# Attention scores from two float32r halves, two heads at a time in the two halves of the array

**Profile.** The page is one execution under the profiler, slowest core; times in us unless marked ns, Lnnn a source line. Parts: engine busy times, 40 slices in busy tenths (PEclk is TensorE's granted clock), DMA queues, the critical chain, the costliest instruction groups (busy, mean ns, idle before and its releaser), DMA issues.

```text
span 1784.1 us, 33037 instructions
## 1 busy us (share of the span) xinstructions
PE 1629.4 (91%) x10748; PEld 699.7 (39%) x10748; DVE 1277.3 (72%) x2701; ACT 934.2 (52%) x1136; POOL 258.6 (14%) x313
## 2 busy tenths in 40 slices
PE   3578999999999999999997888699999999999788
PEld 1332333333333333333332545234444444444365
DVE  3759888878888788888841587778878868887132
ACT  2301656656666566666676332036656655656643
POOL 2449980000000000000001233100000000000011
PEclk8655999999999999999998999679999999999899
DMA  8332130000000000000000011200101101100001
GB/s 208 106 114 88 55 105 28 28 30 28 22 19 19 28 28 28 28 28 1 2 2 18 19 44 54 102 32 37 47 30 41 43 30 44 40 29 2 1 18 30
DMA packets 37196, 73.87 MB, mean 41 GB/s; under 512 B 7216, under 2 KB 28848, under 8 KB 32096
## 3 DMA queue, kind: packets, MB, share of 16 engines
q1 hardware_dynamic: 34240, 61.71, 10.0%
q0 software_dynamic: 2784, 9.96, 1.7%
HBM read 56.19 MB, written 14.68 MB: 40 GB/s over the span
## 4 chain that ended last, share of the span: by engine, by line
PE 78%; DVE 9%; issue 4%; SPq 3%; POOL 2%; ACT 2%; DMA 1%; DVEq 0%; POOLq 0%; ACTq 0%
PE PS L813 22%; PE PS L829 21%; PE PS L794 20%; DVE MX L934 4%; PE PS L798 3%; PE PS L308 3%; PE PS L834 3%; PE PS L843 2%; DVE WORK L572 2%; PE PS L347 1%; PE PS L293 1%; SPq L671 1%; PE PS L312 1%; SPq L1093 1%; POOL RS L501 1%
## 5 line engine op out<-in xcount | busy, mean ns | idle before, releaser
L934 DVE TENSOR_REDUCE MX<-PS 128x1 f32<-128x512 f32 (+3 forms) x1792 | 1037.3, 628 | 257.9 <-PE PS L834 158.3
L883 ACT ACTIVATE WORK<-PS 128x1024 f32<-128x1024 f32 (+3 forms) x896 | 793.3, 932 | 569.5 <-PE PS L798 401.2
L829 PE MATMUL PS<-KA,QA 96*128 96x512 bf16 (+3 forms) x1792 | 622.9, 381 | 20.3 <-SPq L1006 10.5
L794 PE MATMUL PS<-QA,KA 99*128 99x512 bf16 (+3 forms) x1792 | 522.2, 360 | 17.2 <-issue 12.9
L813 PE MATMUL PS<-WORK,VR 128*9 128x512 f32 (+3 forms) x3584 | 432.4, 555 | 0.5 <-ACT WORK L883 0.5
L829 PEld LDWEIGHTS PS<-KA,QA 96*128 96x128 bf16 x1792 | 166.9, 99 | 512.5 <-DVE MX L934 372.0
L794 PEld LDWEIGHTS PS<-QA,KA 99*128 99x128 bf16 x1792 | 168.5, 99 | 169.4 <-ACT WORK L883 37.6
L973 POOL COPY VR<-V 128x288 f32 (+1 forms) x32 | 13.4, 428 | 955.5 <-PE PS L813 937.0
L1034 POOL TENSOR_TENSOR WORK<-WORK 128x256 f32<-128x256 f32 (+1 forms) x156 | 125.7, 833 | 13.2 <-DMA WORK<-in_up_w 7.2
L834 PE MATMUL PS<-DIST,IDB 128*128 128x128 bf16 x512 | 117.3, 229 | 0.0
L834 PE MATMUL PS<-MASK,IDB 128*128 128x128 bf16 x512 | 113.7, 230 | 0.0
(11 more groups left out here) (81 smaller groups left out, 965.9 us busy)
## 6 DMA issues: line engine op xcount, KB each, us to landing
QA<-qs SPq DMA_DIRECT2D x96, 192.0 KB
KA<-ks SPq DMA_DIRECT2D x32, 576.0 KB
qs<-SPL SPq DMA_DIRECT2D x16, 384.0 KB, 2.6
ks<-SPL SPq DMA_DIRECT2D x16, 384.0 KB, 2.6
WORK<-in_up_w POOLq DMA_DIRECT2D x9, 512.0 KB, 8.2
WORK<-in_down_w POOLq DMA_DIRECT2D x9, 512.0 KB, 4.1
X<-in_x SPq DMA_DIRECT2D x4, 512.0 KB, 7.5
out<-X SPq DMA_DIRECT2D x8, 256.0 KB, 2.3
```

Source lines behind the costliest of these rows:

```text
L794: mm = pe.matmul(PS[:, 2 * pair + hh, lo:CH], KA[:, g, h, kb * P:(kb + 1) * P], QA[:, g, h, qc * CH + lo:(qc + 1) * CH], start=True, stop= ...
L829: mm = pe.matmul(bank_[:, 0:width], QA[0:R_MAX, g, h, qt * P:(qt + 1) * P], KA[0:R_MAX, g, h, half * CH:half * CH + width], start=True, st ...
L883: nc.scalar.activation(PR[:, 2 * ((g * ns + s) % 2) + pair, :, lo:CH], PS[:, 2 * pair:2 * pair + 2, lo:CH], ACT.Exp).then_inc(a.exp_done, 1)
L934: nc.vector.tensor_reduce(MX[:, item[1] % 2, h * KT + qt, half:half + 1], bank_[:, 0:width], AX_X, ALU.max).then_inc(a.sm_free, 1)
```

**Timings so far.**

| quantity | value |
|---|---|
| time, median of 3 runs (lowest to highest) | 1785.44 us (1785.26 to 1791.96) |
| span of the profiled execution | 1784.1 us |
| the three executions timed | 1791.96, 1785.44, 1785.26 us |
| TensorE (PE) busy | 1629.4 us, 91% |
| VectorE (DVE) busy | 1277.3 us, 72% |
| ScalarE (ACT) busy | 934.2 us, 52% |
| GpSimd (POOL) busy | 258.6 us, 14% |

**Task.**

```python
x = x + attn_a(layernorm(x))   # full softmax attention, scores + ALiBi: -|i-j| * 0.5**h
x = x + ffn(layernorm(x))      # 128->512, butterfly, gelu, butterfly, 512->128
x = x + attn_b(layernorm(x))   # causal attention, low-rank projections, rotary on half of a head
x = x + ffn(layernorm(x))
# both attentions: att = softmax(scores); y = (att @ v) @ W
```

**Change tried.**

- Queries and keys become two parts in float32r (`SPLIT = 2`), the first rounded by the write, the second the difference: 32 contraction rows in place of 72. With the maximum's and the bias' rows a head takes 50 rows at most and lies in partitions 0 to 63 or 64 to 127, so that two heads' products go to the upper and the lower half of the array.
- A piece now covers two heads: two banks, and one `tensor_reduce` over both. Two such slots of two banks are used in turn.
- Scores go through a ring of three banks, and ScalarE takes the exponential of one bank at a time.
- Diagonal blocks are added by four bfloat16 products of 64 rows for two heads.
- The values are read from `V`; GpSimd's copies (`VR`) are gone. The maxima are split in two parts by three operations in place of five.
- The loops over the batches are unrolled. The order on TensorE between two steps is scores, half of the pieces, scores, the other half, weighted values. `LEAD` and `ROWS_LAG` count double pieces: 10 and 4 in place of 28 and 9.

```diff
-SPLIT = 3
+SPLIT = 2
-LEAD = 28
-ROWS_LAG = 9
+LEAD = 10
+ROWS_LAG = 4
-SIDES = 3
+SCORE_BANKS = 3
+MAX_SLOTS = 2
-        QA = sb("QA", [R_ALL, G, HG, T], BF16)
-        KA = sb("KA", [R_ALL, G, HG, T], BF16)
+        QA = sb("QA", [P, G, 2, T], F32R)
+        KA = sb("KA", [P, G, 2, T], F32R)
...
+        def score_bank(n):
+            return n % SCORE_BANKS
+        def side_banks(k):
+            first = SCORE_BANKS + 2 * (k % MAX_SLOTS)
+            return PS[:, first:first + 2, :]
+        def head_rows(e, n, first=0):
+            return slice(HALF_ROWS * e + first, HALF_ROWS * e + first + n)
...
-            batch(0)
-            with e.Fori(1, B) as it:
+            for it in range(B):
                 batch(it)
...
-                nc.vector.tensor_tensor(r, q, SPL[:, j, qk, 0, :], ALU.subtract).then_inc(c.split_step[j], 1)
-                nc.vector.tensor_copy(SPL[:, j, qk, 1, :], r).then_inc(c.split_step[j], 1)
+                nc.vector.tensor_copy(SPL[:, j, qk, 0, :], q32[j][qk]).then_inc(c.split_step[j], 1)
...
-                if m is not None:
-                    pe.wait_ge(a.exp_done, m)
-                for hh in range(2):
-                    mm = pe.matmul(PS[:, 2 * pair + hh, lo:CH], KA[:, g, h, kb * P:(kb + 1) * P],
-                                   QA[:, g, h, qc * CH + lo:(qc + 1) * CH], start=True, stop=not has)
-                    if has:
-                        mm = pe.matmul(PS[:, 2 * pair + hh, diagonal:diagonal + P], IDB[:, :], block, ...)
-                mm.then_inc(a.st_full, 1)
+                for e in range(2):
+                    n = 4 * t + 2 * pair + e
+                    if n >= SCORE_BANKS:
+                        pe.wait_ge(a.exp_done, n - SCORE_BANKS + 1)
+                    rows = head_rows(e, a.rows)
+                    mm = pe.matmul(PS[:, score_bank(n), lo:CH], KA[rows, g, pair, kb * P:(kb + 1) * P],
+                                   QA[rows, g, pair, qc * CH + lo:(qc + 1) * CH], start=True, stop=not has)
+                    if not has:
+                        mm.then_inc(a.score_full, 1)
+                if has:
+                    for mm in diagonal_blocks(...):
+                        mm.then_inc(a.score_full, 1)
+            def diagonal_blocks(to, block):
+                for f in range(2):
+                    last = [pe.matmul(to[e], HALVES[head_rows(e, HALF_ROWS), f, :],
+                                      block[head_rows(e, HALF_ROWS), f, :], start=False, stop=f == 1)
+                            for e in range(2)]
+                return last
...
-                    mm = pe.matmul(bank_[:, 0:width], QA[0:R_MAX, g, h, qt * P:(qt + 1) * P],
-                                   KA[0:R_MAX, g, h, half * CH:half * CH + width], ...)
+                    for e in range(2):
+                        rows = head_rows(e, a.max_rows)
+                        mm = pe.matmul(banks[:, e, 0:width], QA[rows, g, pair, qt * P:(qt + 1) * P],
+                                       KA[rows, g, pair, half * CH:half * CH + width], ...)
...
+            for t in range(total):
+                todo = a.side[t]
+                cut = (len(todo) + 1) // 2
+                if t + 1 < total:
+                    scores(t + 1, 0)
+                for x in todo[:cut]:
+                    side(*x)
+                if t + 1 < total:
+                    scores(t + 1, 1)
+                for x in todo[cut:]:
+                    side(*x)
+                weighted(t)
...
-                nc.scalar.activation(PR[:, 2 * ((g * ns + s) % 2) + pair, :, lo:CH],
-                                     PS[:, 2 * pair:2 * pair + 2, lo:CH], ACT.Exp).then_inc(a.exp_done, 1)
+                for i in range(4):
+                    n = 4 * t + i
+                    act.wait_ge(a.score_full, n + 1)
+                    if i == 0 and t >= 2:
+                        act.wait_ge(a.pv_done, t - 1)
+                    nc.scalar.activation(PR[:, t % 2, i, lo:CH], PS[:, score_bank(n), lo:CH],
+                                         ACT.Exp).then_inc(a.exp_done, 1)
...
-                    nc.vector.tensor_reduce(MX[:, item[1] % 2, h * KT + qt, half:half + 1], bank_[:, 0:width],
-                                            AX_X, ALU.max).then_inc(a.sm_free, 1)
+                    nc.vector.tensor_reduce(to, banks[:, :, 0:width], AX_X, ALU.max).then_inc(a.side_free, 1)
```

More of the change, by code:

```diff
@@ L40 @@
 F32 = mybir.dt.float32
+F32R = mybir.dt.float32r
 BF16 = mybir.dt.bfloat16
@@ L55, in attention_plan @@
                 steps.append((qc, kb, lo))
-    for h in range(HG):
+    for pair in range(2):
         for qt in range(KT):
@@ L620, in slot @@
                     stats(*first, 0)
[L621 to L625, removed]
+                if third and c.project == 1:
+                    project(*third, 0)
                 if first:
@@ L694, in __init__, with plan @@
                 self.ot_turned = sem(f"{n}_ot_turned")
-                self.sm_full = sem(f"{n}_sm_full")
-                self.sm_free = sem(f"{n}_sm_free")
+                self.side_full = sem(f"{n}_side_full")
+                self.side_free = sem(f"{n}_side_free")
                 self.parts = sem(f"{n}_parts")
                 self.dchain = sem(f"{n}_dchain")
[L701 to L723, removed]
+                self.plan()
+            def plan(self):
                 n = len(self.pieces)
+                weight = [(CH - lo) + LATENCY for _, _, lo in self.steps]
                 cost = [self.pieces[(i + LEAD) % n][3] + 64 for i in range(n)]
-                weight = [(CH - lo) * 2 + (256 if 0 <= kb * P - qc * CH < CH else 0) + LATENCY
-                          for qc, kb, lo in self.steps]
                 quota, i, spent, done = [], 0, 0, 0
@@ L739, in shares @@
                 quota[-1] += n - i
[L740 to L750, removed]
-                half = next(i for i, (qc, _, _) in enumerate(self.steps) if qc == 1)
[L752 to L764, removed]
-        AA, AB = Attention(0), Attention(1)
[L768 to L772, removed]
@@ L774, in unit_of, with pieces @@
-        def unit_of(it, g):
-            return (it, g) if g < G else (it + 1, g - G)
+                def pieces(first, count):
+                    for p in range(first, first + count):
+                        if p < n * self.units:
+                            yield ("piece", p // n, p % n)
+                        if p % n == ROWS_LAG - 1 and 0 < p // n <= self.units:
+                            yield ("rows", p // n - 1, 0)
+                half = next(i for i, (qc, _, _) in enumerate(self.steps) if qc == 1)
@@ new lines, in plan @@
+                side = {-1: list(pieces(0, n + LEAD))}
+                for u in range(self.units):
+                    for s in range(self.ns):
+                        items = list(pieces((u + 1) * n + LEAD + sum(quota[:s]), quota[s]))
+                        if s == half + 2:
+                            items.append(("out", u, 0))
+                        if u and s == 2:
+                            items.append(("out", u - 1, 1))
+                        side[u * self.ns + s] = items
+                side[self.units * self.ns] = [("out", self.units - 1, 1)]
@@ L779, in attention_pe, with scores @@
+                k = 0
+                self.side = {}
+                for t in range(-1, self.units * self.ns + 1):
+                    self.side[t] = []
+                    for item in side[t]:
+                        self.side[t].append((k, item))
+                        k += 1
+        AA, AB = Attention(0), Attention(1)
         def attention_pe(pe, a):
             ns = a.ns
-            def scores(it, g, s, pair, m):
-                b, g = unit_of(it, g)
+            def diagonal_blocks(to, block):
[4 more added lines that the diff above has]
+                return last
+            def scores(t, pair):
+                u, s = divmod(t, ns)
@@ L800, in scores @@
-                mm.then_inc(a.st_full, 1)
-            def weighted(it, g, s):
-                qc, kb, lo = a.steps[s]
-                t = it * (G * ns) + (g * ns + s)
-                if s == 0:
-                    pe.wait_ge(a.values, it * G + (g + 1))
-                if kb == 0:
-                    pe.wait_ge(a.ot_free, it * (G * NC) + (NC * g + qc + 1))
-                pe.wait_ge(a.exp_done, t * 2 + 2)
+                    pe.wait_ge(a.maxed[g], (u // G + 1) * 64)
+                diagonal = kb * P - qc * CH
@@ new lines, in scores @@
+                has = 0 <= diagonal < CH
+                for e in range(2):
[7 more added lines that the diff above has]
+                        mm.then_inc(a.score_full, 1)
@@ new lines, in scores, with weighted @@
+                if has:
+                    block = DIST[:, g, pair, :, :] if a.layer == 0 else MASK[:, 0, :, :]
+                    for mm in diagonal_blocks([PS[:, score_bank(4 * t + 2 * pair + e), diagonal:diagonal + P]
+                                               for e in range(2)], block):
```

(191 more changed lines are left out.)

214 lines of the change are left out of this document (87 added, 127 removed).

**Effect.** Slower: a run takes 19.6% more time than it did.

The changed kernel takes 2140.54 us (median of 4 runs, 2125.93 to 2143.80), the kernel before 1785.35 us in the same comparison: 1.1965 times as long, 95% interval 1.1918 to 1.2012. The profiled execution took 2141.78 us, its span is 2139.7 us.

The account below looks back on a forecast made before the run. TensorE was taken as fullest at 2.75 us a step, joined with VectorE and ScalarE to 2.85 us; savings of 77 us, 77 us, about 15 us and a few for copies gave 1610 us, range 1490 to 1720 us.

Parts of the forecast that it names:

- Two heads side by side halve the products, from 2.6 to 1.3 us a step: First attention stage, TensorE: maxima and score products of two heads share the array, so both terms halve to 1.3 us.
- The strongest way to a slower kernel: A float32r product costs twice a bf16 one: TensorE about 4 us a step, near 2000 us; chance of slower 0.16.
- VectorE at 2.3 us and ScalarE at 2.4 us a step: First attention stage: two-bank reductions of about 1.22 us; four single-bank exponentials a step of about 596 ns each.
- 0.4 us a step saved in the causal stage, 77 us in all: Second attention stage, 192 steps: diagonals spare TensorE more there, saving 0.4 us a step, 77 us.
- 2.85 us a step in the first stage, 77 us saved: First attention stage: step falls from 3.15 to 2.85 us, 0.30 us over 256 steps, 77 us.
- 15 us saved in the opening maxima: Opening maxima: 92 single ones become 42 double ones, saving about 15 us.
- Copies save a few more: Copies: a few more us saved, with no exact size given.

**Why the prediction was wrong.**

The main cause of the slowdown: in the steps of the causal stage TensorE's granted clock fell from a mean of 0.99 to 0.60, between its two levels of 1.2 and 2.4 GHz and mostly at the lower one, and these steps took 793.8 us in place of 499.0, 295 of the 356 us lost in all. The clock fell with the number of rows in the products there. The change took out the zero bias rows of the causal stage, and left 34 and 32 rows a head, two heads at a time, of 128. With zero rows put back, 50 a head, and otherwise only two more small loads a unit, the clock was 0.99 from 1300 to 1700 us and the kernel took 1901.92 instead of 2140.54 us. The other way round, with the first attention stage cut down to 34 and 32 rows, its clock fell to 0.50 in parts and the kernel took 2376.16 us, in a single run.

What about the narrow products brings the clock down was not shown. With 34 and 32 rows in turn a pair of products is followed by the next after 0.43 us at full clock, with 50 rows after 0.31 to 0.34 us, so that both runs changed the rows and the closeness of the products together. This looser sequence costs time by itself as well, some 0.1 us a pair at full clock, so that not all of the time regained with 50 rows is the clock's.

The Trainium skill, "TensorE: Matmul & The Clock Gate", section "What's actually happening", names these two levels and says that the gate goes by how busy the engine has been recently. The traces agree on the levels. Busy time as the profile counts it doesn't tell which one is granted: with 34 and 32 rows in the first stage, TensorE was busy for 99.97 of 100 us at 0.50, and for 96.93 of another 100 us at 1.00.

Point by point:

- **Two heads side by side halve the products, from 2.6 to 1.3 us a step.** The 1.3 us came out, the halving did not. In the first stage a pair is followed by the next after about 0.33 us, 1.3 us for four pairs; but the eight products before came every 0.22 us, about 1.75 us. The prediction took its terms from recorded durations, which overlap: 1.38, 1.23, 1.05 and 0.9 us add up to 4.56 us in a step that lasted 3.15 us. TensorE was spared some 0.4 us of products a step, not 1.3 us. The strongest way to a slower kernel, a costly float32r product, did not happen, although its 2000 us lay nearer to the measured time than the forecast did.
- **VectorE at 2.3 us and ScalarE at 2.4 us a step.** Right in size: a double reduction took 1224 ns and an exponential 599 ns, as forecast. By busy time it was 327.9 / 136 = 2.41 us for VectorE and 288.3 / 136 = 2.12 us for ScalarE, whose exponentials overlap a little when they follow one another.
- **0.4 us a step saved in the causal stage, 77 us in all.** This is the step that failed. It counted on TensorE being spared more there, by the diagonal blocks, and carried TensorE's durations over from a stage at full clock; nothing asked whether the narrower products would keep it. The steps of this stage took 793.8 us in place of 499.0: 1.5 us a step lost instead of 0.4 us saved. Even with 50 rows, at a clock of 0.97, they took 550.1 us. Of these last 51 us the trace shows only that the wait for exponentials stands here too, 106.8 us of TensorE's weight loads in 400 us; they were not taken apart.
- **2.85 us a step in the first stage, 77 us saved.** Wrong as well: 3.16 us, and the stage's steps 23 us longer. The sum put TensorE at 2.75 us and allowed 0.1 us for the joining of three engines; the step lies 0.4 us above 2.75. The second product of each pair of scores waits for the first exponential of the pair before, and the work that TensorE has meanwhile is unequal: a piece and nothing more in one gap, a piece and the weighted values in the other. With both pieces in the short gap (and 50 rows everywhere) the step fell to 3.00 us and the kernel from 1901.92 to 1863.84 us; with the weighted values moved over instead, it took 1914.09 us, no gain. With five score banks bought by a single slot for the maxima, the kernel took 2688.81 us: one wait was exchanged for a longer one, and the clock fell in both stages, to 0.81 and 0.51. How much of the 0.4 us the ring of three banks holds stayed open.
- **15 us saved in the opening maxima.** Wrong: the openings became 10.8 and 18.7 us longer. In the changed kernel the first scores wait 17.4 us in the first stage and 19.2 us in the causal one for the transfer of the row maxima, with no more pieces to do. In the trace before this wait is 2.3 us in the causal stage, and none is listed in the first, where TensorE still had pieces to multiply. Why the transfer takes so long was not traced.
- **Copies save a few more.** Not seen: the first piece began 14.7 us later. What the copies alone saved, no run measured.

**What to carry to other kernels.**

Before narrowing a product, look at the granted clock of the stage and ask whether the new form will keep it. Rows that compute nothing can be worth keeping: here pairs of products over 50 rows a head, 16 or 18 of them zeros, mostly came every 0.31 to 0.34 us, pairs without the zeros every 0.43 us at full clock and every 0.72 us at half. When two engines pass banks back and forth through a short ring, lay the in-order engine's other work evenly between the turns, and count the wait per turn, not the busy time per step. Durations from rows at full clock may be added up for a new form only where the new form is known to keep that clock, and recorded durations that overlap are no sum at all: check that the terms of the step before add up to its measured length.

**What the runs showed of the hardware.**

The same instructions over the same number of rows ran at either level of the clock, for long stretches. With 34 and 32 rows in the first attention stage, TensorE was busy for 99.97 us of 300 to 400 us at 0.50, and for 96.93 us of 900 to 1000 us at 1.00, the wide steps of full softmax in both. In the causal stage of the changed kernel the clock rose and fell about once a unit: 0.50 from 1500 to 1520 us, 0.93 from 1520 to 1540, 0.50 from 1540 to 1560. The rows put back were zero on one side of the product, the queries', and the clock came back with them all the same. With 50 rows and a wait of 0.96 us added in each step the clock fell to a mean of 0.81 in the first stage.

A pair of float32r products of 512 columns over 50 rows, in the two halves of the array, was mostly followed by the next after 0.31 to 0.34 us at full clock, weight loads included. Pairs of 34 and of 32 rows in turn were so after 0.43 us, and after 0.72 us at half clock, with nothing in the profile that they waited for. The weight load of a float32r product took 184 ns, of the bfloat16 one before it 98 ns.
